# Combining stage of a two-layer transformer: normalising on GpSimd, evacuations on ScalarE, two gate weights added once

### What does this kernel compute?

```python
# end of layer 0: each token takes two experts' results by weight
x = x + jnp.tanh(g_ffn[0]) * _L0_ffn_ref(_layernorm(x), ...)     # sum over 2 of weights * picked

# start of layer 1: q = layernorm(x), and key and value are both the context
x = x + jnp.tanh(g_xattn[1]) * _L1_xattn_ref(_layernorm(x), ctx_1024, ctx_1024, igate_w, igate_b, fgate_w, fgate_b, ln_scale)

def _mlstm_cell(q, k, v, igate_w, igate_b, fgate_w, fgate_b, ln_scale):
    ifg = jnp.concatenate([q, k, v], axis=-1)        # 128 x 384
    ig = (ifg @ igate_w.T + igate_b).T               # 8 heads
    fg = (ifg @ fgate_w.T + fgate_b).T
    ...                                              # decays, scores, products

def _layernorm(x, axis=-1, eps=1e-05):
    m = jnp.mean(x, axis=axis, keepdims=True)
    v = jnp.var(x, axis=axis, keepdims=True)
    return (x - m) / jnp.sqrt(v + eps)
```

### Which lines change?

GpSimd, after the power, also normalises the rows. ScalarE no longer copies the context, but does both copies out of PSUM; TensorE turns the context straight from `cx`. Key and value weights are added once (`wkv`), so that each tile has two gate products in place of three. VectorE keeps the weighted additions and the statistics, now with all buffers in two copies and no weaving. Mean and variance go straight into `mvx`, where GpSimd overwrites the variance in place.

```diff
--- before.py
+++ after.py
@@ -840,13 +840,12 @@
     nT3 = sb(stB, "nT3", [96, B // 4, P], BF16)
     with ExitStack() as st:
         yg = sb(st, "yg_b", [P, 2, TOPK, P])
-        tmp = sb(st, "tmp_b", [P, P])
-        st6 = sb(st, "st6_b", [P, 6])
-        mv = sb(st, "mv_b", [P, 2, 2])
+        tmp = sb(st, "tmp_b", [P, 2, P])
+        st6 = sb(st, "st6_b", [P, 2, 6])
         xn = sb(st, "xn_b", [P, 2, P])
         xT = sb(st, "xT_b", [P, 2, 2, P])
-        cT_in = sb(st, "cT_in", [P, 2, P])
-        s_ctx = sem(st, "ctx_copied_b")
+        wkv = sb(st, "wkv_b", [P, 2 * NH1])
+        s_wkv = sem(st, "weights_added_b")
         pT, pG = ps(st, "pT_b"), ps(st, "pG_b")
         names = ("x_added", "norm_step", "var_ready", "rstd_ready", "xn_ready", "turned", "xT_ready", "gates_mm", "gates_read", "w_in")
         s = {n: sem(st, n + "_b") for n in names}
@@ -867,75 +866,59 @@
 
             @block.gpsimd
             def _(g):
-                def root(i, k, h):
+                def normed(i, k, h):
                     g.wait_ge(s["var_ready"], i + 1)
-                    mo = mvx[:, bass.ds(i, 1), :].rearrange("p a n -> p (a n)")
-                    g.tensor_tensor(mo[:, 1:2], mv[:, k, 1:2], half[:], ALU.pow)
-                    g.tensor_copy(mo[:, 0:1], mv[:, k, 0:1]).then_inc(s["rstd_ready"], 1)
-                skewed(B, [(1, root)])
+                    g.tensor_tensor(mvx[:, i, 1:2], mvx[:, i, 1:2], half[:], ALU.pow).then_inc(s["rstd_ready"], 1)
+                    wait(g, s["turned"], i - 1)
+                    g.wait_ge(s["rstd_ready"], i + 1)
+                    g.tensor_scalar(xn[:, k, :], xs[:, i, :], mvx[:, i, 0:1], mvx[:, i, 1:2], ALU.subtract, ALU.mult).then_inc(s["xn_ready"], 1)
+                skewed(B, [(0, normed)])
 
             @block.vector
             def _(v):
+                v.tensor_tensor(wkv[:], wgate[:, 1, :], wgate[:, 2, :], ALU.add).then_inc(s_wkv, 1)
+
                 def combine(i, k, h):
                     v.wait_ge(s_g[k], 16 * (h + 1))
-                    xv = xs[:, bass.ds(i, 1), :].rearrange("p a d -> p (a d)")
-                    wv = wt[:, bass.ds(i, 1), :].rearrange("p a n -> p (a n)")
                     ch = Chain(v, s["norm_step"], i, 3)
-                    yield from ch.step(v.scalar_tensor_tensor(tmp[:], yg[:, k, 0, :], wv[:, 0:1], xv, ALU.mult, ALU.add))
-                    v.scalar_tensor_tensor(xv, yg[:, k, 1, :], wv[:, 1:2], tmp[:], ALU.mult, ALU.add).then_inc(s["x_added"], 1)
+                    yield from ch.step(v.scalar_tensor_tensor(tmp[:, k, :], yg[:, k, 0, :], wt[:, i, 0:1], xs[:, i, :], ALU.mult, ALU.add))
+                    v.scalar_tensor_tensor(xs[:, i, :], yg[:, k, 1, :], wt[:, i, 1:2], tmp[:, k, :], ALU.mult, ALU.add).then_inc(s["x_added"], 1)
                     yield
-                    wait(v, s["x_added"], i + 1)
-                    yield from ch.step(v.bn_stats(st6[:], xv))
-                    wait(v, s["rstd_ready"], i - 1)
-                    yield from ch.step(v.bn_aggr(mv[:, k, :], st6[:]))
+                    v.wait_ge(s["x_added"], i + 1)
+                    yield from ch.step(v.bn_stats(st6[:, k, :], xs[:, i, :]))
+                    yield from ch.step(v.bn_aggr(mvx[:, i, :], st6[:, k, :]))
                     ch.end()
-                    v.tensor_scalar(mv[:, k, 1:2], mv[:, k, 1:2], LN_EPS, None, ALU.add).then_inc(s["var_ready"], 1)
-
-                def normed(i, k, h):
-                    v.wait_ge(s["rstd_ready"], i + 1)
-                    wait(v, s["turned"], i - 1)
-                    mo = mvx[:, bass.ds(i, 1), :].rearrange("p a n -> p (a n)")
-                    v.tensor_scalar(xn[:, k, :], xs[:, bass.ds(i, 1), :].rearrange("p a d -> p (a d)"), mo[:, 0:1], mo[:, 1:2],
-                                    ALU.subtract, ALU.mult).then_inc(s["xn_ready"], 1)
-
-                def turned(i, k, h):
-                    yield
-                    v.wait_ge(s["turned"], i + 1)
-                    wait(v, s["gates_mm"], i - 1)
-                    v.tensor_copy(xT[:, k].rearrange("p a s -> p (a s)"), pT[:, 0:2 * P]).then_inc(s["xT_ready"], 1)
-
-                def gates(i, k, h):
-                    yield
-                    yield
-                    v.wait_ge(s["gates_mm"], i + 1)
-                    v.tensor_copy(gall[:, :, bass.ds(i, 1), :].rearrange("p n a h -> p n (a h)"),
-                                  pG[:, 0:2 * NH1].rearrange("p (n h) -> p n h", n=2)).then_inc(s["gates_read"], 1)
-                skewed(B, [[(1, combine), (-1, normed), (-2, turned), (-3, gates)]])
+                    v.tensor_scalar(mvx[:, i, 1:2], mvx[:, i, 1:2], LN_EPS, None, ALU.add).then_inc(s["var_ready"], 1)
+                skewed(B, [(0, combine)])
 
             @block.tensor
             def _(pe):
                 def turn(i, k, h):
                     pe.wait_ge(s["xn_ready"], i + 1)
-                    pe.wait_ge(s_ctx, i + 1)
                     wait(pe, s["xT_ready"], i)
-                    nc.tensor.transpose(pT[:, 0:P], xn[:, k, :], ident)
-                    nc.tensor.transpose(pT[:, P:2 * P], cT_in[:, k, :], ident).then_inc(s["turned"], 1)
+                    nc.tensor.transpose(pT[:, P:2 * P], cx[:, i, :], ident)
+                    nc.tensor.transpose(pT[:, 0:P], xn[:, k, :], ident).then_inc(s["turned"], 1)
 
                 def gate(i, k, h):
                     pe.wait_ge(s["xT_ready"], i + 1)
                     wait(pe, s["gates_read"], i)
-                    for r in range(3):
-                        last = nc.tensor.matmul(pG[:, 0:2 * NH1], xT[:, k, min(r, 1), :], wgate[:, r, :], start=r == 0, stop=r == 2)
-                    last.then_inc(s["gates_mm"], 1)
-                skewed(B, [(-1, turn), (-2, gate)])
+                    if i == 0:
+                        pe.wait_ge(s_wkv, 1)
+                    nc.tensor.matmul(pG[:, 0:2 * NH1], xT[:, k, 0, :], wgate[:, 0, :], start=True, stop=False)
+                    nc.tensor.matmul(pG[:, 0:2 * NH1], xT[:, k, 1, :], wkv[:], start=False, stop=True).then_inc(s["gates_mm"], 1)
+                skewed(B, [(0, turn), (-1, gate)])
 
             @block.scalar
             def _(act):
-
-                def context(i, k, h):
-                    wait(act, s["turned"], i - 1)
-                    nc.scalar.activation(cT_in[:, k, :], cx[:, bass.ds(i, 1), :].rearrange("p a d -> p (a d)"), ACT.Copy).then_inc(s_ctx, 1)
-                skewed(B, [(0, context)])
+                def turned(i, k, h):
+                    act.wait_ge(s["turned"], i + 1)
+                    wait(act, s["gates_mm"], i - 1)
+                    nc.scalar.activation(xT[:, k].rearrange("p a s -> p (a s)"), pT[:, 0:2 * P], ACT.Copy).then_inc(s["xT_ready"], 1)
+
+                def gates(i, k, h):
+                    act.wait_ge(s["gates_mm"], i + 1)
+                    nc.scalar.activation(gall[:, :, i, :], pG[:, 0:2 * NH1].rearrange("p (n h) -> p n h", n=2), ACT.Copy).then_inc(s["gates_read"], 1)
+                skewed(B, [(0, turned), (-1, gates)])
 
 
     with ExitStack() as st:
```

### Where does the old version spend its time?

How to read it: one execution, slowest core, us unless ns; L and a number is a source line. 1 busy time by engine, 2 the same in 40 slices (tenths; PEclk the granted TensorE clock), 3 DMA queues, 4 the chain that set the end, 5 groups by cost and what they waited for, 6 DMA issues and landing times. The chain is left out here.

```text
span 1291.8 us, 31240 instructions
## 1 busy us (share of the span) xinstructions
PE 1026.4 (79%) x10505; PEld 866.7 (67%) x10505; DVE 849.8 (66%) x3215; ACT 564.3 (44%) x1445; POOL 550.8 (43%) x874
## 2 busy tenths in 40 slices
PE   2788888884578877719768888459999999999991
PEld 1455555552377776719646666339999999999991
DVE  4788888876355555529769999854555555555543
ACT  1466666652134443401257777213444444444440
POOL 3344444420167777614235555212444444444430
PEclk9899999996599999955579999658999999999996
DMA  6311111000531111152100000000000000000105
GB/s 175 82 35 35 32 35 35 22 12 9 182 130 49 49 48 50 44 162 71 33 2 13 16 14 16 15 6 20 26 26 24 26 26 26 24 26 26 26 20 201
DMA packets 65821, 60.44 MB, mean 47 GB/s; under 512 B 16352, under 2 KB 53440, under 8 KB 65664
## 3 DMA queue, kind: packets, MB, share of 16 engines
q1 hardware_dynamic: 49296, 39.79, 10.0%
q0 software_dynamic: 9088, 18.63, 5.0%
q10 hardware_dynamic: 7280, 0.03, 0.3%
HBM read 42.82 MB, written 15.60 MB: 45 GB/s over the span
## 5 line engine op out<-in xcount | busy, mean ns | idle before, releaser
L764 PE MATMUL pm_f<-in_f,w_f 128*128 128x128 f32 x3408 | 414.6, 279 | 9.5 <-ACT in_f L786 8.1
L764 PEld LDWEIGHTS pm_f<-in_f,w_f 128*128 128x128 f32 x3408 | 399.0, 195 | 15.6 <-issue 13.7
L786 ACT ACTIVATE in_f<-pm_f,b_f 128x128 f32<-128x128 f32 x852 | 243.4, 368 | 374.2 <-PE pm_f L764 372.9
L811 DVE COPY w_f<-wts 128x512 f32 (+1 forms) x355 | 212.7, 602 | 129.5 <-issue 105.3
L740 POOL DMA_INDIRECT results<-y_f,dst x142 | 144.0, 1014 | 237.1 <-DVE y_f L819 220.5
L736 POOL DMA_INDIRECT xg_f<-normed,src x142 | 171.9, 1211 | 138.1 <-issue 40.2
L774 PE MATMUL pm_f<-w_f,in_f 128*128 128x128 f32 x1136 | 152.9, 278 | 0.9 <-DVE y_f L819 0.9
L774 PEld LDWEIGHTS pm_f<-w_f,in_f 128*128 128x128 f32 x1136 | 141.0, 195 | 1.3 <-ACT in_f L786 1.3
L819 DVE TENSOR_TENSOR y_f<-pm_f,b_f 128x128 f32<-128x128 f32 x142 | 40.6, 286 | 130.6 <-PE pm_f L774 129.1
L415 DVE TENSOR_REDUCE mx<-p 128x4 f32<-128x512 f32 x128 | 82.4, 686 | 27.8 <-PE p L505 26.0
L752 PE MATMUL pt_f<-cf,xg_f 128*128 128x128 f32 x142 | 43.0, 303 | 53.7 <-DMA xg_f<-normed,src 52.5
(11 more groups left out here) (245 smaller groups left out, 1882.3 us busy)
## 6 DMA issues: line engine op xcount, KB each, us to landing
wts<-in_L_ffn_W SPq DMA_DIRECT2D x8, 1024.0 KB, 13.8
wts<-in_L_ffn_W SPq DMA_DIRECT2D x2, 2048.0 KB, 8.7
wts<-in_L_ffn_W SPq DMA_DIRECT2D x16, 256.0 KB, 6.4
normed<-xn SPq DMA_DIRECT2D x64, 64.0 KB, 1.5
yg_b<-results SPq DMA_DIRECT2D x32, 128.0 KB, 2.0
wts<-results SPq DMA_DIRECT2D x8, 512.0 KB, 6.5
xg_f<-normed,src POOLq DMA_INDIRECT x142, 3.0
results<-y_f,dst POOLq DMA_INDIRECT x142, 2.3
```

Source lines behind the costliest of these rows:

```text
L764: last = mm(to, wb[n][:, k, c * F + f * P:c * F + (f + 1) * P], act_in[n][:, k, c * P:(c + 1) * P], start=c == 0, stop=c == chunks - 1)
L786: last = nc.scalar.activation(act_in[n + 1][:, k, f * P:(f + 1) * P], pmm[n][:, f * P:(f + 1) * P], fn, bias=bb[n][:, k, f:f + 1])
L811: v.tensor_copy(wb[n][:, k, :], frm)
```

### How fast was the old version?

| what | value |
|---|---|
| time, median of 3 (lowest to highest) | 1290.28 us (1290.15 to 1294.24) |
| the profiled execution: time, span | 1293.6 us, 1291.8 us |
| busy over the span: TensorE, its weight loads, VectorE, ScalarE, GpSimd | 1026.4, 866.7, 849.8, 564.3, 550.8 us |
| granted TensorE clock, mean | 0.897 |

### What did the forecast say?

The loads, at 1.48 us a tile, were taken to set the pace: 31 x 1.48 = 45.9 plus about 5.2 for the last tile gives 51.1 us in place of 65.5, 14.4 less, so 1276 us; range 1271 to 1284.

### Did it help?

The kernel now needs 0.97% less time.

The changed kernel took 1279.71 us (median; 1278.42 to 1281.24) against 1290.26 us before, timed beside it; the ratio is 0.9903 with a 95% interval of 0.9884 to 0.9922. The forecast was 1276 us, range 1271 to 1284.

The account below looks back on a forecast made before the run.

Parts of the forecast that it names:

- Two engines were full, and both had to be relieved: Combining stretch: VectorE busy 14.44 and TensorE 14.12 of 15 us, so relief on one engine alone would be worth little.
- TensorE's term: Gate products in the combining stretch: one of three dropped, some 0.45 us, period from about 1.8 to about 1.35.
- VectorE's term: Weighted additions and statistics in the combining stretch: five dependent instructions a tile stay on VectorE, 1.39 us unwoven.
- the step that failed: Pace of the combining stretch: loads set it at 1.48 us a tile, with GpSimd at about 1.2.
- The term that was mis-sized: GpSimd's 128x128 normalising after the power: priced by the nearest GpSimd row, an addition-like operation, at 0.46 us.
- The load loop: Load, landing, wait for the combine two tiles back, additions and signals: 2.95 us for two tiles, 1.48 for one.
- The sum: Whole stretch: 31 x 1.48 = 45.9, plus about 5.2 for the last tile, 51.1 us in place of 65.5.
- The risk that was named: GpSimd's normalising at 1.5 us: its period 2.3, the stretch 77 us, the kernel about 1301; chance of slower 0.06.

### Why was the prediction right in direction and size, and wrong about the limit?

The stretch is the time from the first weighted addition to the last copy of gate values, 65.5 us before.

**Two engines were full, and both had to be relieved: right, and the main cause.** The prediction held that VectorE and TensorE were both full in the combining stretch, so that relief of one would be worth little. Of 15 us they were busy 14.44 and 14.12 in the kernel before. The changed kernel takes 53.6 us for the stretch in place of 65.5. With the third gate product put back, VectorE stays relieved, but TensorE runs without a gap at 1.80 us a tile and the stretch is 62.4 us (the kernel 1287.77). With the merged weights alone in the kernel before, TensorE is busy only 10.58 of 15 us, but VectorE still takes 1.86 us a tile and the stretch is 63.8 (the kernel 1289.82). So the parts alone gave 3.1 and 1.7 us, and together 11.9: most of the gain belongs to neither part, but to both.

**TensorE's term: nearly right.** One product was put at some 0.45 us, for a fall from about 1.8 to about 1.35 a tile at a granted clock of 0.50. The traces have 1.80 with three products. With two, in the kernel before with the merged weights alone, the last tiles are 1.26 and 1.27 apart on TensorE, once VectorE has no additions left: one product is worth some 0.53.

**VectorE's term: right only by itself.** Its five dependent instructions took 1.39 us a tile at the start of the stretch, before and after the change. In the middle of the changed kernel they take 1.50 to 1.51, because the second weighted addition takes 0.47 beside GpSimd's normalising and 0.35 without it. The prediction put this at nothing.

**What sets the pace: the step that failed.** The prediction gave the pace to the loads, at 1.48 us a tile, and to GpSimd about 1.2. GpSimd sets it, at 1.50: the power 0.56, a wait of 0.18 for it, the normalising 0.80. The term that was mis-sized is the normalising, put at 0.46 by a subtraction of two tiles of the same shape on the same engine; it measured 0.815 on the mean. That the forecast time held in spite of the wrong limit is luck: 1.48 and 1.50 lie so close. VectorE runs at 1.50 in the middle too, but there its variance is ready 0.95 us before GpSimd takes it, so GpSimd doesn't wait for VectorE. The load loop itself was sized well: with half of the normalising left out, GpSimd no longer held the pace, and two tiles took 2.88 us against the 2.95 forecast. But that made the stretch only 52.9 us, since the loads came in its place, with two late loads that each made one step some 1.25 us longer. VectorE's chain alone would have allowed 1.38 a tile. With four load buffers and the full normalising the period stayed 1.50 and the stretch was 52.8. Only with both did it fall to 49.0, at 1.38 a tile.

**The sum: 51.1 us forecast, 53.6 measured.** The 31 steps between first and last tile took 47.5 (573.39 to 620.89), 1.53 each, not 45.9; the other 6.1 are the first tile's way to TensorE and the last tile's way out, put at 5.2 without a row for it. That makes the gain 11.9 us in place of 14.4. The medians differ by 10.6 us; executions of the changed kernel spread over 2.8 us, so the difference between 10.6 and 11.9 can't be told from that spread.

**The risk that was named did not come, but was the right one.** GpSimd's normalising, with two operands per row, was named as what could turn the change into a loss, at 1.5 us for it. It cost 0.8, nearly twice the subtraction, and its period of 1.50 is 0.1 a tile above the 1.38 at which VectorE ran by itself.

**What stays open.** Which part of the normalising makes it dear (its two operands per row, or its two operations) was not tried, nor why single loads come late. The 0.7 and 0.8 us of the two single relieves come from one execution each, and late loads alone cost 1.0 us in the changed kernel's, so those two figures are rough; the 4.6 is well clear of that. Leaving out half of the normalising shortened GpSimd's work and also ended the slowing of VectorE, and no run separates the two.

### What carries over to other kernels?

Where two engines are both over 90% busy in a stretch, a change that relieves one may give little and a change that relieves both much more, so such parts have to be judged together: here 3.1 and 1.7 us alone, 11.9 together. When work moves to an idle engine, price that engine's new period from the same operation, or with a wide margin where the trace has none: a row of the same shape but another operation was off by 0.35 us of 0.8, and that engine became the limit. Price the relieved engine again as well, from instructions that run beside the moved work: VectorE's five took 1.39 us alone and 1.50 beside it. After such a change look for limits within a tenth of each other; relieving one of them (0.7 or 0.8 us here) says little about relieving all (4.6).

### What did the runs show of the hardware?

GpSimd's normalising, with one input tile and two operands per row, took 797 ns (median) for 128 columns and 583 for 64: by an estimate from these two, 3.3 ns a column and some 370 fixed. VectorE took 346 for the same normalising in the kernel before, and GpSimd 459 (mean) for the subtraction of two 128x128 tiles in another block. The page GPSIMD Engine Reference of the Trainium skill, section 4.1 Engine selection, puts operations with one input tile at roughly line rate on GpSimd and those with two at about half the speed of VectorE. This trace disagrees for this form: the operation with one input tile was slower than the one with two.

VectorE's second weighted addition, which reads two tiles in SBUF, took 0.35 us in the kernel before and 0.47 where it began 0.11 us into GpSimd's normalising (602.01 beside 601.90 in the changed kernel). With four buffers that was its median (472 ns); with half of the normalising left out, where the two overlapped by 0.07 us at most, its longest was 353. The same page, section 8 Key points, says that the two engines share SBUF interfaces, with contention for VectorE instructions of two SBUF inputs; the trace agrees. The slowing goes both ways: in the changed kernel, where one of VectorE's two weighted additions began within 0.07 us of the normalising, the addition kept its 0.35 and the normalising took 0.91 to 0.95 in place of 0.80. With four buffers VectorE ran ahead at 1.38 a tile until its second addition came to lie 0.11 us into the normalising, and from there both engines went at 1.50. That this slowing holds VectorE at GpSimd's pace is read from the trace and was not tested by itself.
